# Four graph layers in one kernel: edge numbers from one scan over the picked rows, the score mask made on VectorE, leaky ReLU ahead of the mask, and a new order

## The chip, the cores and the metric

One Trainium2 chip, all 8 cores. Each core works on its own 2 of the 16 samples and holds all weights and the whole adjacency matrix; nothing is exchanged between cores. The metric is the device time in microseconds (us) of the slowest core. Engines: PE (TensorE, matrix products; its weight loads are PEld), DVE (VectorE), ACT (ScalarE), POOL (GpSimd) and SP (SyncE, which issues most DMAs). Each works through its own queue in program order and waits on semaphores.

## The reference

`x` is 16 x 512 nodes x 128 features, `adj` is 512 x 512, positive on the diagonal and elsewhere with probability 0.0039. Four residual layers follow each other, each on `relu(layernorm(x))`. The first two matter here:

```python
# layer 0: graph attention, then a GIN and an MLP
h = x @ Wp + bp
scores = (h @ a_src)[:, :, None] + (h @ a_dst)[:, None, :]
scores = where(scores >= 0, scores, 0.2 * scores)
scores = where(A_final <= 0, finfo.min, scores)
attn = softmax(scores, axis=-1)
h_gat = relu(layernorm((attn * A_final) @ h))
z = relu(layernorm(((1 + eps) * h_gat + A_final @ h_gat) @ W1 + b1))
out = relu(z @ W2 + b2 + h_gat)

# layer 1: the i-th edge in row-major order gets e[i]; every edge from the 128th on gets the last one
m = adj > 0
idx = cumsum(m.reshape(-1).astype(int32)) - 1
A = softmax(where(m, e[0][idx].reshape(adj.shape), -9e15), axis=1)
out = (A * eye) @ (x @ W[0]) + (A * (1 - eye)) @ (x @ W[1]) + bias
```

Layer 2 is a Chebyshev convolution with the normalised Laplacian of `adj`, layer 3 a pairwise attention. They are computed as before.

## The kernel before, in words

The 512 nodes lie as 4 tiles (`t`) of 128 partitions; the two samples of a core are `q` = 0 and 1. Everything stays on the chip after the loads. Each engine has a written list of steps in `ORDER` (lines 37 to 73): a name such as `scores.0` calls that engine's `step("scores", 0)`, a name without a number calls `prepare`. The lists alone set the order, and semaphores tie the engines together. PE works in fp32 for most products (two passes each), with adjacency-like matrices in pairs of fp16.

Layer 0 for sample q, in steps: `x_turn` (PE transposes, ACT copies to `s_fT`, L464), `score_cols` (L1156) and `score_rows` (L1151) on PE give the source and destination terms, `project` (L1116, L1123) gives `h`. DVE `scores` adds the mask to the row term from PSUM and takes the running maximum (L835, into `s_t`), ACT `scores` adds the source term and applies the leaky ReLU (L480, `s_t` to `s_e`), DVE `negmax` and `negmax2` (L842, L846) turn the maximum of the unshifted scores into that of the leaky ones, ACT `exp` (L486) sums on the way. PE `weigh` transposes (L1174), DVE `weigh` multiplies by the adjacency (L852), PE `heads` (L1181) multiplies by `h`. Then `heads_stats`, `heads_gain`, `heads_root`, `heads_shift` on DVE, `gat_out` on ACT (L490, L491), `gin` on PE (L1129, L1130, L1133), `mlp_*` after it; `mlp_apply` is ACT's L468.

Beside it the attention of layer 1 is prepared: DVE `edges` compares the adjacency with 0 (L587, one instruction), `count` scans each of four tiles along its rows (L592), PE `edge_starts` sums edges by column (L1057) and turns row counts into row starts, DVE `pick` and `pick_ends` mark which row holds which of the first 128 edges, DVE `number` multiplies counts by edges (L611), PE `picked` gathers the picked rows of `number`, DVE `one_hot` compares them with `first_col`. ACT `gat_mask` (L390) makes the score mask from `edge`. `edge_args`, `edge_max` and ACT `edge_exp` (L411) are the softmax over the picked edges; `late_*` handles edges past the 128th and rows that have none; `late_diag` is L737. PE `att_0` to `att_3` build `att_t`, which ACT copies out of PSUM; after it `l1_apply` (L447) and `l1_high` feed layer 1's products. ACT `gin_high` (L399) and `lap_scale` (L434) prepare other matrices. In layer 3, PE `l3_self.0`, `pair_rows.1` (L1262) and `pair_cols.1` follow ACT's copy `l3_turn.1` (L523), and `l3_early` is L1287.

## Time and profile before

| what | value |
|---|---|
| time, median of 2 runs | 110.93 us (110.71 to 111.15) |
| the profiled execution's own time | 110.9 us |
| its span, slowest core (core 6) | 109.2 us |
| spans of all cores | 108.4 to 109.2 us |
| busy in the span | PE 94.9, DVE 81.9, ACT 68.3, POOL 25.4 us |
| granted clock of PE, mean of the core | 0.937 (0.937 to 0.969 over the cores) |

The span runs from the first to the last instruction of a core; 1.7 us of the execution's 110.9 lie outside it. All times below are in core 6's span. A granted clock of 1.00 is 2.4 GHz, one of 0.50 is 1.2 GHz. An engine can be busy nearly all the time and still not set the end; the chain of waits tells which one does.

### The profile page before, as it was taken

How to read it: one execution, taken by the hardware profiler on the slowest of the kernel's cores; microseconds unless marked ns; L12 is line 12 of the kernel's file. 1: busy time of each engine (PE TensorE's matmuls, PEld its weight loads, DVE VectorE, ACT ScalarE, POOL GpSimd, SP SyncE). 2: the span in 40 equal slices, each digit the busy share in tenths (PEclk: the TensorE clock that was granted, in tenths of full speed). 3: DMA queues.
4: the chain of work that ended last, by engine and by line, in shares of the span. 5: the costliest groups of instructions: out<-in, count | busy, mean ns of one | idle time of the engine just before them, and what ended most of it. 6: DMA issues, size and time to landing. Idle time of an engine off the chain costs nothing.

```text
span 109.2 us, 2097 instructions; the slowest of 8 cores (108.4 to 109.2 us)
## 1 busy us (share of the span) xinstructions
PE 94.9 (87%) x697; PEld 71.7 (66%) x697; DVE 81.9 (75%) x346; ACT 68.3 (63%) x165; POOL 25.4 (23%) x32
## 2 busy tenths in 40 slices
PE   4993999999989689999795979999999979893980
PEld 1352859698978637366564557668977967693970
DVE  0069999999969999998848948865685637668861
ACT  3126899999999193577899791643543423579400
POOL 7400000079416040405990059200000000000000
PEclk9998555569999999999999999999999999999999
DMA  1989940000000000000000000000000000000005
GB/s 20 209 259 361 337 137 0 9 0 0 3 0 0 0 0 0 9 0 0 0 0 0 6 0 0 0 0 0 6 0 3 0 6 0 3 0 0 0 0 192
DMA packets 1460, 4.26 MB, mean 39 GB/s; under 512 B 293, under 2 KB 554, under 8 KB 1194
## 3 DMA queue, kind: packets, MB, share of 16 engines
q1 hardware_dynamic: 1162, 3.94, 11.3%
q10 hardware_dynamic: 288, 0.20, 0.9%
q8 instruction: 5, 0.08, 0.3%
q14 instruction: 5, 0.04, 0.1%
HBM read 3.61 MB, written 0.52 MB: 38 GB/s over the span
## 4 chain that ended last, share of the span: by engine, by line
PE 49%; DVE 25%; ACT 13%; DMA 6%; issue 3%; SPq 0%; ACTq 0%; DVEq 0%
PE bank L1123 11%; DMA x_all<-x 6%; PE bank L1138 4%; PE bank L1287 4%; PE bank L1151 4%; PE bank L1181 3%; PE bank L1246 3%; ACT att_t L421 3%; PE bank L1156 3%; PE bank L1129 2%; PE bank L1133 2%; PE bank L1130 2%; DVE s_t L891 2%; DVE g_pt L852 2%; DVE g_y L876 2%
## 5 line engine op out<-in xcount | busy, mean ns | idle before, releaser
L1123 PE MATMUL bank<-w,s_e 128*128 128x128 f32 x80 | 10.8, 280 | 1.1 <-ACT s_e L523 0.7
L1123 PEld LDWEIGHTS bank<-w,s_e 128*128 128x128 f32 x80 | 9.9, 191 | 2.2 <-ACT s_e L523 0.9
L319 POOL TENSOR_TENSOR gin_t<-adj_t,gin_t 128x1024 f16<-128x1024 f32 x2 | 4.6, 2294 | 18.5 <-ACT gin_t L399 18.5
L1019 PE MATMUL bank<-ones 128*128 128x512 f16 x17 | 6.4, 563 | 1.6 <-POOL eps_col L287 1.6
L1181 PE MATMUL bank<-s_h,g_pt 128*128 128x128 f32 x64 | 7.7, 278 | 0.0
L1181 PEld LDWEIGHTS bank<-s_h,g_pt 128*128 128x128 f32 x64 | 7.3, 192 | 0.2
L348 POOL TENSOR_TENSOR lap_t<-lap_f,lap_t 128x1024 f16<-128x1024 f32 x2 | 4.7, 2354 | 6.6 <-ACT lap_t L441 6.6
L1019 PEld LDWEIGHTS bank<-ones 128*128 128x128 f16 x17 | 2.3, 138 | 5.3 <-issue 3.5
L338 POOL TENSOR_TENSOR lap_f<-lap_s,deg_row 128x1024 f32<-128x1024 f32 x2 | 4.7, 2354 | 4.3 <-ACT deg_row L438 4.3
L486 ACT ACTIVATE s_e<-s_e,s_s 128x512 f32<-128x512 f32 x8 | 5.7, 711 | 0.0
L773 DVE BATCH_NORM_STATS2 s_stats<-x_all 128x6 f32<-128x128 f32 x8 | 1.7, 280 | 5.0 <-DMA x_all<-x 5.0
L1287 PE MATMUL bank<-s_e,s_t 128*128 128x128 f32 x32 | 4.0, 279 | 1.7 <-DVE s_e L997 1.7
L852 DVE TENSOR_TENSOR g_pt<-bank,adj_t 128x512 f32<-128x512 f32 x8 | 4.9, 679 | 0.2 <-PE bank L1174 0.2
L480 ACT ACTIVATE s_e<-s_t,s_s 128x512 f32<-128x512 f32 x8 | 5.1, 711 | 0.0
L835 DVE CUSTOM_DVE_ANT_0 s_t<-bank,gat_mask 128x512 f32<-128x512 f32 x8 | 5.0, 688 | 0.0
L1174 PE MATMUL bank<-ident,s_e 128*128 128x128 f32 x32 | 4.2, 274 | 0.8 <-DVE g_pt L852 0.8
L1287 PEld LDWEIGHTS bank<-s_e,s_t 128*128 128x128 f32 x32 | 3.7, 192 | 1.8 <-issue 1.8
L1138 PE MATMUL bank<-ident,g_pt 128*128 128x128 f32 x24 | 3.7, 275 | 1.1 <-ACT g_pt L447 1.1
L592 DVE TENSOR_TENSOR_SCAN count<-edge 128x512 f16<-128x512 f16 x4 | 4.6, 1193 | 0.0
L421 ACT ACTIVATE att_t<-bank 128x512 f16<-128x512 f32 x8 | 4.3, 600 | 0.3 <-PE bank L1100 0.3
L1156 PEld LDWEIGHTS bank<-score_w,s_fT 128*128 128x128 f32 x16 | 3.6, 328 | 1.4 <-issue 1.4
L361 POOL TENSOR_TENSOR s_e<-g_hg,s_e 128x512 f16<-128x512 f32 x2 | 2.3, 1156 | 9.2 <-ACT g_hg L491 9.2
(294 smaller groups left out, 278.1 us busy)
## 6 DMA issues: line engine op xcount, KB each, us to landing
adj_n<-adj_rows SPq DMA_DIRECT2D x1, 1024.0 KB, 9.2
adj_t<-adj_cols SPq DMA_DIRECT2D x1, 1024.0 KB, 11.7
w<-weights SPq DMA_DIRECT2D x1, 576.0 KB, 12.2
x_all<-x SPq DMA_DIRECT2D x2, 256.0 KB, 5.4
out<-x_all SPq DMA_DIRECT2D x2, 256.0 KB, 2.0
w<-weights ACTq DMA_DIRECT2D x1, 192.0 KB, 6.4
rows<-vectors SPq DMA_DIRECT2D x1, 192.0 KB, 8.4
cols<-columns ACTq DMA_DIRECT2D x1, 4.0 KB, 4.7
```

Source lines behind the costliest of these rows:

```text
L338: pool.tensor_tensor(lap_f[:, h], lap_s[:, h], deg_row[:].unsqueeze(1).broadcast_to([P, TH, N]), ALU.mult).then_inc(S["lap_made"], 1)
L421: act.activation(att_t[:, part, j], att_bank[part][:], ACT.Copy).then_inc(S["att_read"], 1)
L480: act.activation(s_e[:, q, t], s_t[:, q, t], ACT.Prelu, bias=s_s[:, q, 0, t:t + 1], alpha=0.2).then_inc(S["s_lrelu"], 1)
L486: act.activation(s_e[:, q, t], s_e[:, q, t], ACT.Exp, bias=s_s[:, q, 4, t:t + 1], accum_out=s_s[:, q, 5, t:t + 1]).then_inc(S["s_exp"], 1)
L835: dve.tensor_tensor_reduce(out=s_t[:, q, t], in0=bank_b[q][:], in1=gat_mask[:, t], scale=1.0, scalar=FLOAT_MIN, op0=ALU.add, op1=ALU.max, ...
L852: dve.tensor_tensor(g_pt[:, q, :, t * P:(t + 1) * P], tiled(weigh_bank[q][t][:]), adj_t[:, :, t * P:(t + 1) * P], ALU.mult).then_inc(S["g_ ...
L1019: pe.matmul(prep0[:], ones16[:], ones16[:].unsqueeze(1).broadcast_to([P, T, P]), start=True, stop=True)
L1123: ins = pe.matmul(b[:, c], f[:, c], m, start=(first and t == 0), stop=(last and t == T - 1))
L1138: ins = pe.transpose(b[:, t * P:(t + 1) * P], src[:, t], ident[:])
L1156: ins = pe.matmul(bank_c[q][:, t:t + 1], s_fT[:, q, t * P:(t + 1) * P], score_w[:, S_SRC:S_SRC + 1], start=True, stop=True)
L1181: ins = pe.matmul(bank_a[q][:, t * P:(t + 1) * P], g_pt[:, q, j, t * P:(t + 1) * P], s_h1[:, q, j], start=(j == 0), stop=(j == T - 1))
L1287: pe.matmul(bank_b[q][:, c], p_e[:, q, j, c], p_g[:, q, j], start=False, stop=False)
```

## The change

- DVE `edges` becomes four instructions, one for each tile, that also sum each row's edges (`accum_out`); the four scans `count`, `row_counts` and the product `number` go. `count16` casts the row counts for PE.
- PE `picked` gathers rows of `edge` itself. DVE then numbers only the gathered 128 rows: `ordinal`, `cap`, one scan `number` (512 columns, reading PSUM), and `one_hot` becomes a product of a comparison with the gathered edges.
- `late_edges` no longer needs edge numbers: `late_from` and `late_from2` go, `late_rows` and `late_share` come.
- `gat_mask` moves from ACT to DVE: four comparisons straight from the adjacency, written as fp32.
- ACT `scores` reads PSUM, adds the source term and applies the leaky ReLU (`s_t`); DVE `scores` adds the mask after it, both inputs in SBUF (`s_e`); `negmax2` goes.
- All four lists of `ORDER` are new.

```diff
-        s_root.0 gin_eye s_root.1 x_apply.0 x_apply.1 x_turn.0 degrees x_turn.1 gat_mask scores.0 gin_high
+        s_root.0 s_root.1 x_apply.0 gin_eye x_turn.0 x_apply.1 degrees scores.0 x_turn.1 project.0 gin_high
...
             pool.memset(minus[:], -1.0)
-            pool.memset(least[:], FLOAT_MIN)
...
+            pool.affine_select(out=not_last[:], in_=ones[:, 0:1], pattern=[[0, 1]], compare_op=ALU.is_gt,
+                               fill=0.0, base=E - 1, channel_multiplier=-1)
...
-                if name == "gat_mask":
-
-                    act.wait_ge(S["edges"], 1)
-                    act.wait_ge(S["consts"], 2)
-                    for t in range(T):
-                        act.activation(gat_mask[:, t], edge[:, t], ACT.Identity, scale=-FLOAT_MIN,
-                                       bias=least[:]).then_inc(S["gat_masked"], 1)
-                elif name == "gin_eye":
+                if name == "gin_eye":
...
                     act.wait_ge(S["s_src"], q + 1)
-                    for t in range(T):
-                        act.wait_ge(S["s_max"], T * q + t + 1)
-                        act.activation(s_e[:, q, t], s_t[:, q, t], ACT.Prelu, bias=s_s[:, q, 0, t:t + 1],
+                    act.wait_ge(S["s_rows"], q + 1)
+                    for t in range(T):
+                        act.activation(s_t[:, q, t], bank_b[q][:], ACT.Prelu, bias=s_s[:, q, 0, t:t + 1],
...
-                    dve.tensor_scalar(edge[:], adj_n[:], 0.0, None, ALU.is_gt).then_inc(S["edges"], 1)
-                elif name == "count":
-
-                    dve.wait_ge(S["edges"], 1)
-                    for t in range(T):
-                        ins = dve.tensor_tensor_scan(count[:, t], edge[:, t], edge[:, t], 0.0, ALU.add, ALU.max)
-                    ins.then_inc(S["edge_counts"], 1)
...
+                    for t in range(T):
+                        ins = dve.tensor_scalar(edge[:, t], adj_n[:, t], 0.0, None, ALU.is_gt, ALU.add,
+                                                accum_out=small[:, K_CNT, t:t + 1])
+                        ins.then_inc(S["edges"], 1)
+                elif name == "gat_mask":
+
+                    dve.wait_ge(S["adj_n_loaded"], 16)
+                    for t in range(T):
+                        dve.tensor_scalar(gat_mask[:, t], adj_n[:, t], 0.0, FLOAT_MIN, ALU.is_le,
+                                          ALU.mult).then_inc(S["gat_masked"], 1)
+                elif name == "count16":
+                    dve.wait_ge(S["edges"], T)
+                    dve.tensor_copy(count16[:], small[:, K_CNT]).then_inc(S["edge_counts"], 1)
...
-                elif name == "number":
-
-                    dve.wait_ge(S["edge_counts"], 1)
-                    dve.tensor_tensor(number[:], count[:], edge[:], ALU.mult).then_inc(S["numbers"], 1)
...
                     for t in range(T):
-                        ins = dve.tensor_scalar(late_edge[:, t], number[:, t], float(E),
-                                                small[:, K_T, t:t + 1], ALU.subtract, ALU.is_gt)
+                        ins = dve.tensor_scalar(late_edge[:, t], edge[:, t], small[:, K_EMPTY, t:t + 1], None,
+                                                ALU.max)
...
+                elif name == "cap":
+                    after("ordinal")
+                    done(dve.tensor_tensor(cap[:], ordinal[:], not_last[:], ALU.add), "cap")
+                elif name == "number":
+
+
+                    after("cap")
+                    done(dve.tensor_tensor_scan(number[:], prep1[:], cap[:].broadcast_to([P, N]), 0.0, ALU.add,
+                                                ALU.min), "number")
                 elif name == "one_hot":
 
-                    after("first_col")
-                    dve.tensor_scalar(one_hot[:], prep1[:], first_col[:], None, ALU.is_equal).then_inc(S["one_hots"], 1)
+                    after("number")
+                    dve.scalar_tensor_tensor(out=one_hot[:], in0=number[:], scalar=ordinal[:], in1=prep1[:],
+                                             op0=ALU.is_equal, op1=ALU.mult).then_inc(S["one_hots"], 1)
...
-                    dve.wait_ge(S["s_rows"], q + 1)
                     for t in range(T):
                         dve.wait_ge(S["gat_masked"], t + 1)
-                        dve.tensor_tensor_reduce(out=s_t[:, q, t], in0=bank_b[q][:], in1=gat_mask[:, t], scale=1.0,
+                        dve.wait_ge(S["s_lrelu"], T * q + t + 1)
+                        dve.tensor_tensor_reduce(out=s_e[:, q, t], in0=s_t[:, q, t], in1=gat_mask[:, t], scale=1.0,
                                                  scalar=FLOAT_MIN, op0=ALU.add, op1=ALU.max,
...
-                        ins = pe.matmul(prep1[:], pick_t[:, t], number[:, t], start=(t == 0), stop=(t == T - 1))
+                        ins = pe.matmul(prep1[:], pick_t[:, t], edge[:, t], start=(t == 0), stop=(t == T - 1))
```

Where the order changes matter most, piece by piece. PE, from the first transposes of layer 0 to the transposes of the weights (`weigh.0`), before (`s_y` is the input of `x_turn`, `score_w` with `s_fT` the score products, L1116 and L1123 `project`, L1045 `pair_weights`):

```order
L1138 MATMUL bank<-ident,s_y 128x128 x8
L1156 MATMUL bank<-score_w,s_fT 128x1 x4
L1151 MATMUL bank<-s_fT,score_w 128x512
L1156 MATMUL bank<-score_w,s_fT 128x1 x4
L1057 MATMUL bank<-ones,edge 128x1 x16
...
L1151 MATMUL bank<-s_fT,score_w 128x512
L1116 MATMUL bank<-bias_hl,bias_pick 128x512
L1123 MATMUL bank<-w,s_fT 128x128 x4
```

And now:

```order
L1135 MATMUL bank<-ident,s_y 128x128 x4
L1153 MATMUL bank<-score_w,s_fT 128x1 x4
L1055 MATMUL bank<-ones,edge 128x1 x16
...
L1148 MATMUL bank<-s_fT,score_w 128x512
L1135 MATMUL bank<-ident,s_y 128x128 x4
L1113 MATMUL bank<-bias_hl,bias_pick 128x512
L1120 MATMUL bank<-w,s_fT 128x128 x4
```

Sample 1's transposes, its score columns and its score rows moved behind sample 0's; the column counts over `edge` come before sample 0's score rows. Nothing was added ahead of `weigh.0`.

ACT, from the exponentials of sample 1 (`exp.1`) to `gat_out.0` (`s_e<-s_t` and `g_hg<-s_t`), before:

```order
L486 ACTIVATE s_e,s_s<-s_e,s_s 128x512 x4
L428 ACTIVATE gin_t<-gin_diag 128x4x128
L434 ACTIVATE lap_s<-adj_t,small 128x512 x4
L381 ACTIVATE g_rstd<-g_rstd,eps_col 128x4
L382 ACTIVATE g_rstd<-g_rstd 128x4
L490 ACTIVATE s_e<-s_t 128x512
L491 ACTIVATE g_hg<-s_t 128x512
L411 ACTIVATE edge_w,small<-edge_w,small 128x128 x4
```

And now:

```order
L480 ACTIVATE s_e,s_s<-s_e,s_s 128x512 x4
L423 ACTIVATE gin_t<-gin_diag 128x4x128
L383 ACTIVATE g_rstd<-g_rstd,eps_col 128x4
L384 ACTIVATE g_rstd<-g_rstd 128x4
L406 ACTIVATE edge_w,small<-edge_w,small 128x128 x4
L408 ACTIVATE small<-small 128x4
L429 ACTIVATE lap_s<-adj_t,small 128x512 x4
L484 ACTIVATE s_e<-s_t 128x512
```

The exponentials of the picked edges (`edge_w`) moved from behind `gat_out.0` to ahead of it, and the scaling of the Laplacian (`lap_s`) stands behind them.

DVE, around the product with the adjacency for sample 0 (`weigh.0`, `g_pt`), before:

```order
L611 TENSOR_TENSOR number<-count,edge 128x2048
L835 ISA s_t,s_s<-bank,gat_mask 128x512
L835 ISA s_s 128x1
...
L852 TENSOR_TENSOR g_pt<-bank,adj_t 128x4x128 x4
L842 SCALAR_TENSOR_TENSOR s_s<-s_s 128x4
L666 TENSOR_TENSOR small<-small 128x4
```

And now:

```order
L850 TENSOR_TENSOR g_pt<-bank,adj_t 128x4x128 x4
L839 ISA s_e,s_s<-s_t,gat_mask 128x512
L839 ISA s_s 128x1
...
L854 RECIPROCAL g_s<-s_s 128x4
L845 TENSOR_SCALAR s_s<-s_s 128x4
L777 BN_STATS g_stats<-bank 128x6 x4
```

Sample 1's masked scores moved from ahead of `weigh.0` to behind it. Ahead of it stand now the softmax arguments of the picked edges (`edge_args`, `edge_max`).

## Rows read from the trace of the kernel before

**Rows 1.** The page: span of the slowest core, and the chain by engine

```profile
span 109.2 us, 2097 instructions; the slowest of 8 cores (108.4 to 109.2 us)
...
PE 49%; DVE 25%; ACT 13%; DMA 6%; issue 3%; SPq 0%; ACTq 0%; DVEq 0%
```

**Rows 2.** Busy time by stretch, core 6: stretch, PE, PEld, DVE, ACT, POOL, PEclk, DMA

```profile
23.00:24.00 1.00, 1.00 (x8) 1.00 (x7) 1.00 (x4) 1.00 (x4) 1.00 (x1) 0.52 0.00 0
...
65.30:109.20 43.90, 37.89 (x343) 31.57 (x343) 28.73 (x116) 18.93 (x53) 3.50 (x2) 1.00 0.04 13
```

**Rows 3.** The chain in order of time, PE from 10.7 us: start, us, what

```profile
10.72 2.02 PE bank L1138 x8
12.73 1.68 PE bank L1156 x8
14.42 1.92 PE bank L1151 x2
...
17.83 0.43 PE bank L1057 x16
...
20.87 1.71 PE bank L1123 x8
22.57 0.43 PE bank L1045 x2
...
24.31 0.89 PE bank L1123 x8
...
27.21 3.73 PE bank L1181 x32
```

**Rows 4.** Timeline of DVE: start, us, instruction, idle before it

```profile
12.29 4.55 DVE L592 TENSOR_TENSOR_SCAN count<-edge 128x512 f16<-128x512 f16 x4
...
21.85 1.22 DVE L611 TENSOR_TENSOR number<-count,edge 128x2048 f16<-128x2048 f16 x1
...
25.74 2.48 DVE L852 TENSOR_TENSOR g_pt<-bank,adj_t 128x512 f32<-128x512 f32 x4 [0.23 <-PE bank L1174]
...
49.01 1.28 DVE L737 TENSOR_TENSOR late_dhl<-ident,late_w 128x512 f16<-128x512 f16 x2
```

**Rows 5.** Groups of DVE and ACT by line and shape: busy us, mean ns

```profile
L835 DVE CUSTOM_DVE_ANT_0 s_t<-bank,gat_mask 128x512 f32<-128x512 f32 x8 | 5.0, 688 | 0.0
...
L963 DVE CUSTOM_DVE_ANT_0 s_t<-s_e,pair_mask 128x256 f32<-128x256 f32 x8 | 2.9, 422 | 1.6 <-ACT s_e L526 1.6
...
L587 DVE TENSOR_SCALAR edge<-adj_n 128x2048 f16<-128x2048 f32 x1 | 1.2, 1221 | 0.0
...
L421 ACT ACTIVATE att_t<-bank 128x512 f16<-128x512 f32 x8 | 4.3, 600 | 0.3 <-PE bank L1100 0.3
...
L411 ACT ACTIVATE edge_w<-edge_w,small 128x128 f32<-128x128 f32 x4 | 1.6, 390 | 0.2 <-DVE small L690 0.2
```

**Rows 6.** Timeline of ACT: start, us, instruction, idle before it

```profile
15.74 2.55 ACT L390 ACTIVATE gat_mask<-edge,least 128x512 f32<-128x512 f16 x4
...
20.65 1.89 ACT L399 ACTIVATE gin_t<-adj_t 128x2048 f16<-128x2048 f32 x1
...
28.86 0.71 ACT L486 ACTIVATE s_e<-s_e,s_s 128x512 f32<-128x512 f32 x1
...
32.21 2.55 ACT L434 ACTIVATE lap_s<-adj_t,small 128x512 f32<-128x512 f32 x4
...
37.91 0.63 ACT L490 ACTIVATE s_e<-s_t 128x512 f16<-128x512 f32 x1 [2.62 <-DVE s_t L891]
...
48.22 1.51 ACT L468 ACTIVATE s_e<-bank,f_rstd 128x128 f32<-128x128 f32 x4
...
58.80 0.88 ACT L447 ACTIVATE g_pt<-x_all,m_rstd 128x128 f32<-128x128 f32 x2
```

**Rows 7.** Timeline of layer 3's second half, ACT and PE

```profile
94.16 0.60 ACT L523 ACTIVATE s_e<-bank 128x512 f32<-128x512 f32 x1 [0.33 <-PE bank L1138]
...
100.38 2.02 PE L1287 MATMUL bank<-s_e,s_t 128*128 128x128 f32 x16 [1.65 <-DVE s_e L997]
```

127 lines of the change are left out of this document (59 added, 68 removed).

## Prediction

> **What bounds the kernel now.** I read four views in this order. The page first: its chain goes 49% through PE, 25% through DVE and 13% through ACT, over a span of 109.2 us [rows 1]. So no single engine is the bound; the stages have different ones. Then the busy time by stretch: from 65.3 us to the end PE works 37.9 of 43.9 us at the full clock [rows 2], and the steps there are hardly touched. What this change can move lies ahead of 65.3 us, apart from a small piece in layer 3. Third, the chain in order of time: from 10.7 us on it runs through PE for some 20 us [rows 3]. The reader should compare two rows of the same work there: `project.0` took 1.71 us, `project.1` 0.89. PE ran at half clock (1.2 GHz) after the load stage and came back to 2.4 GHz just before 24 us, where the granted clock of one microsecond is still 0.52 [rows 2, 3]. Last, the timelines of DVE and ACT beside it: DVE scans for 4.55 us, and starts `weigh.0` at 25.74 us, only 0.23 us after its input allowed it [rows 4]; ACT has no gap until it waits 2.62 us ahead of `gat_out.0` at 37.91 [rows 6]. Three engines are full together in the first 30 us, PE leading by a few tenths. Freeing DVE and ACT there is worth what PE lets through.
>
> **The change part by part.** DVE loses the scans (4.55) and the product (1.22) [rows 4], with four small instructions some 6.2 us. It gains: `edges` in four pieces that sum. The compare without a sum took 1.22 us for all 2048 columns; with a sum the nearest row is the masked maximum, 688 ns for 512 columns [rows 5]. So between 1.2 and 2.8 us; I take 2.4, near the upper row, as that is the one that also writes an accumulator. `gat_mask`: the same compare of 2048 columns, four times started: 1.2 to 1.5 us, I take 1.4. `number`: one tile's scan, 4.55 / 4 = 1.14 us [rows 4]; from PSUM it may cost 0.7 more, if reading adds a pass, or nothing; I take 1.15. `one_hot`, `late_edges` and five small ones come out even to 0.2 us. Net: DVE has some 2.7 us less to do, ACT 2.55 us (its mask [rows 6]).
>
> The masked maximum now reads two fp32 tiles from SBUF. The trace has that form: 422 ns for 256 columns with both inputs in SBUF, against 688 ns for 512 with one in PSUM [rows 5]; the difference, 266 ns for 256 columns, is one column in 1.04 ns, so the second SBUF input costs nothing. I leave it at 688; the bound above, if the new pair were slower after all, is 8 x 0.53 = 4.3 us on DVE. The Trainium skill says the opposite (Vector Engine (DVE) Microarchitecture Reference, "Points that are easy to get wrong"): two SBUF sources that aren't bf16 halve the throughput of such an instruction. By it the 256 columns should have taken 0.27 us longer than they did; this trace disagrees, and I go by the trace.
>
> PE up to `weigh.0` has the same work in a new order. On core 6, from the rows of the chain: `x_turn.0` alone (1.0, half of 2.02) starts at about 10.5 and ends 11.5; then a new gap of 0.7 while ACT copies (0.6, as its copy of this size [rows 7]), which `x_turn.1` hid before; `score_cols.0` 1.7 to 13.9; column counts 0.5 to 14.4 (`edges`, started at 11.0, is done by 13.4: hidden, by 0.5); `score_rows.0` 1.9 to 16.3; `x_turn.1` 1.0, `project.0` 2.1, `pair_weights` 1.5 to 21.0; `score_cols.1` 1.5 at half clock. If the clock comes back where it did, near 24, `project.1` and `score_rows.1` end at 25.4. But the order now puts the wide products (score rows, transposes, project, pair weights) in one row from 14.4 to 21, where before the narrow column products and counts stood between them. Before it rose, PE had been without narrow products since about 18.5. I therefore expect it back at 20 to 21 on most cores; the four steps after it then cost 0.3, 1.1, 1.1 and 1.0 us, and `weigh.0` begins at T = 24.0, between 22.8 (ACT's first exponential is ready at 22.7) and 25.4. Before it was 25.2, and DVE took it up at 25.74.
>
> ACT: `scores.0` starts with the score rows at 16.3 and costs 2.55 (four tiles, as [rows 6]), two copies 1.2, `gin_high` 1.9: `exp.0` at 22.0, 1.1 us earlier than before. DVE's `scores.0` stands behind `edges`, the mask and the picks, and ends at 21.2, `negmax.0` at 21.9: hidden by 0.1 us only; each 0.1 that `edges` costs more comes on top of `exp.0`, but PE doesn't ask for it before T.
>
> From T on: DVE `weigh.0` T + 0.6 to T + 3.1 (2.48 [rows 4]), `scores.1` four times 0.62 (5.0 / 8 [rows 5]) to T + 5.6, `negmax.1` T + 5.8. That is the price of the move of `scores.1` behind `weigh.0`: `exp.1` starts at 29.8 instead of 28.86 [rows 6], and ends at 32.6. Then ACT does `gin_diag` and `heads_root.0` (1.1), `edge_exp` (1.6 [rows 5] and 0.2) and `lap_scale` (2.55), so `gat_out.0` starts at 38.1. Queued behind `exp.1` are thus DVE's `edge_sum`, which waits for `edge_exp` until 35.6, and behind it on DVE `heads_root.0` and `heads_shift.0`, ready 37.4. Before `gat_out.0` was at 37.91: +0.2 us here. The 2.62 us of idle time before it are the cover, and they are used up.
>
> Then it turns: DVE has `edge_args`, `edge_max` and their small followers (1.5 us) no longer between `heads_shift.0` and `heads_shift.1`, so `gin.1` starts some 1.4 us earlier. The scan `number` comes in behind it, hidden while PE makes `mlp_in.0`. `mlp_apply.0` starts at 46.5 instead of 48.22 [rows 6]: -1.7. `late_diag`, 1.28 us [rows 4], now stands behind sample 1's root and ends near 51.4 instead of 50.3, so `att_0` is later by 1.1; but PE does `mlp_out.0` and ACT `mlp_apply.1` meanwhile, which stood between the attention tiles before. ACT's `mlp_apply.1` ends at 52.5; after it come the eight copies of the tiles (4.3 [rows 5]), `mlp_turn.1` and a root (1.1, estimated from copies of 0.6), so `l1_apply.0` starts at 57.9 instead of 58.80 [rows 6]: -0.9. The stretch after it keeps that.
>
> Layer 3: `l3_self.0` no longer stands ahead of `pair_rows.1`. PE's wait of 1.65 us before `l3_early` [rows 7] takes it in. Worth 0 to 0.9; but `pair_rows.1` also waits for ACT's copy, which runs from 94.16 to 94.76 [rows 7] and lay mostly beside `l3_self.0`: I take 0.2.
>
> Sum: span 109.2 - 0.9 - 0.2 = 108.1; with the 1.7 us outside the span (110.9 the profiled execution), 109.8. The median of the runs shown is 110.93, the same within 0.1.
>
> **The rivals.**
> *Clock back late, slower.* If the clock returns no earlier than 24 us, T is 25.4, everything behind moves by 1.4: `exp.1` ends at 34.0, `gat_out.0` starts at 39.5, and the end is at 109.8 + 1.4 = 111.2. It decides from T above 25.1 on, where the 1.1 us won in the middle are eaten. For it: the slowest core counts, and the copy gap of 0.7 us is new. Against it: the wide products stand closer. In a sentence of the Trainium skill (TensorE: Matmul & The Clock Gate, "PE-mode transpose") transposes do not count as PE activity for the clock; by that, `x_turn.1` would be a hole in the row, and this rival the likelier; no row here settles it.
> *Clock back early and ACT never waits.* If it is back by 18 us, T is 22.8, DVE's `scores.1` runs at ACT's heels, `exp.1` starts at 28.9, `gat_out.0` at 37.1 and the end moves 1.0 further: 108.8.
> *DVE was the bound all along.* Its scans and product alone hold 5.8 of the first 24 us [rows 4]; if its net 2.7 us came off the path whole, with the 0.2 of layer 3: 108.0. Against it: PE holds the chain from 10.7 to 30.9 us [rows 3].
> *The masked maximum halves its rate* with two SBUF inputs. Of the 4.3 us on DVE half stands on the path (`scores.1`): 109.8 + 2.1 = 111.9. Against it the rows of two SBUF inputs.
>
> **How the numbers follow.** Forecast 109.8 with 0.51; late clock 111.2 with 0.21; early clock 108.8 with 0.15; DVE 108.0 with 0.09; halved rate 111.9 with 0.04. The range for 8 in 10 is 108.4 to 111.4: it takes in the early and the late clock. Its lower end also covers `edges` at 1.2 us, its upper end `number` at 1.85 and `edges` at 2.8. Faster or slower by over 2% (below 108.7 or above 113.1), about what a measurement of this kernel can tell from no change: the DVE case and nearly half of the early clock give 0.17, the halved rate with a late clock 0.03.
>
> **What would show it.** In the profile after: `edge` four times near 0.6 us; the fp32 masked maximum at 690 ns; PE's first transposes of `weigh.0` at 24 us with the clock at 1.00 from 20 to 21; no idle time of ACT ahead of `gat_out.0` near 38; `mlp_apply.0` near 46.5; `l1_apply.0` near 57.9; PE idle before `l3_early` nearly gone. I am wrong if `weigh.0` begins after 25 us on the slowest core, or if ACT or DVE waits anew between 38 and 58 us.

## The result: 5% slower, and where the time went

| | before | after |
|---|---|---|
| median | 111.34 us (110.71 to 111.82, 10 runs) | 116.85 us (116.61 to 117.18, 11 runs) |
| profiled execution: its time, its span | 110.9, 109.2 us | 117.03, 115.3 us |
| ratio | | 1.050, 95% interval 1.047 to 1.053 |

Medians are over all runs of a kernel; the ratio leaves out those in which some cores ran slower throughout at a lower clock. The forecast was 109.8 us, with "slower by over 2%" at 0.03. The page of the profile after has the chain shared out nearly as before [rows 1]: the engines' shares don't tell what happened.

```profile
span 115.3 us, 2100 instructions; the slowest of 8 cores (112.8 to 115.3 us)
PE 94.4 (82%) x697; PEld 71.0 (62%) x697; DVE 85.9 (75%) x352; ACT 65.9 (57%) x161; POOL 25.7 (22%) x32
```

One number is odd. DVE has less to do by design, and is busy 85.9 us instead of 81.9. The groups by line say which instruction it is: `edge_max` (L643) takes 1470 ns, though it is unchanged and took 284 ns in the kernel before (L655 there, shown first).

```profile
L655 DVE CUSTOM_DVE_ANT_0 edge_w<-pick_neg,rows 128x128 f32<-128x128 f32 x4 | 0.9, 284 | 0.0
```

```profile
L643 DVE CUSTOM_DVE_ANT_0 edge_w<-pick_neg,rows 128x128 f32<-128x128 f32 x4 | 5.7, 1470 | 0.0
...
L839 DVE CUSTOM_DVE_ANT_0 s_e<-s_t,gat_mask 128x512 f32<-128x512 f32 x8 | 5.0, 684 | 0.0
...
L583 DVE TENSOR_SCALAR_CACHE_REDUCE edge<-adj_n 128x512 f16<-128x512 f32 x4 | 2.5, 684 | 1.2 <-DMA adj_n<-adj_rows 1.2
```

The timelines of DVE and of POOL on core 7, one under the other, show what it waits for.

```profile
22.58 0.94 DVE L643 CUSTOM_DVE_ANT_0 edge_w<-pick_neg,rows 128x128 f32<-128x128 f32 x1
...
23.46 2.21 DVE L643 CUSTOM_DVE_ANT_0 edge_w<-pick_neg,rows 128x128 f32<-128x128 f32 x1
...
25.59 2.20 DVE L643 CUSTOM_DVE_ANT_0 edge_w<-pick_neg,rows 128x128 f32<-128x128 f32 x1
...
27.72 0.53 DVE L643 CUSTOM_DVE_ANT_0 edge_w<-pick_neg,rows 128x128 f32<-128x128 f32 x1
...
28.19 2.64 DVE L850 TENSOR_TENSOR g_pt<-bank,adj_t 128x512 f32<-128x512 f32 x4
...
62.20 0.51 DVE L791 SCALAR_TENSOR_TENSOR m_rstd<-m_mv,m_rstd 128x4 f32<-128x4 f32 x1 [1.90 <-ACT m_rstd L384]
...
62.94 1.12 DVE L797 SCALAR_TENSOR_TENSOR m_rstd<-m_rstd 128x4 f32<-128x4 f32 x1
```

```profile
22.34 1.04 POOL L316 TENSOR_TENSOR deg_diag<-ident,small 128x512 f32<-128x512 f32 x1 [18.11 <-DVE small L797]
23.34 4.31 POOL L321 TENSOR_TENSOR gin_t<-adj_t,gin_t 128x1024 f16<-128x1024 f32 x2
27.61 0.50 POOL L355 TENSOR_TENSOR w_l1d<-w 128x128 f32<-128x128 f32 x1
28.07 0.50 POOL L356 TENSOR_TENSOR w_l2d<-w 128x128 f32<-128x128 f32 x1
```

POOL's instructions end at about 23.4, 25.5, 27.6 and 28.1, and each `edge_max` ends just behind one of them: it gets one turn between two. The other seven cores show the same: 1.57 us as the median of the four, 2.21 as the longest. `weigh.0` (L850), which has one of its inputs in PSUM, runs beside POOL at nearly its old pace (2.64 us, 2.48 [rows 4]). This waiting lies inside the instruction, not in front of it, so DVE counts as busy and no idle time names POOL. Taking the 4.8 us of `edge_max`, 1.3 of `m_root.0` and 0.8 of a step beside `gin_fix` off the 85.9 leaves 79.0. The 81.9 before hold some 1.2 us of such waits themselves (small steps from 52.17 us on, in `f_root.1` above all), so the work itself became less by somewhat under 2 us.

What follows is in the rows of PE and of the clock, on the same core.

```profile
22.67 1.98 PE L1171 MATMUL bank<-ident,s_e 128*128 128x128 f32 x12 [0.62 <-ACT s_e L480]
29.01 1.08 PE L1171 MATMUL bank<-ident,s_e 128*128 128x128 f32 x4 [4.37 <-DVE g_pt L850]
29.89 6.12 PE L1178 MATMUL bank<-s_h,g_pt 128*128 128x128 f32 x32
...
71.10 1.16 PE L1120 MATMUL bank<-w,s_t 128*128 128x128 f32 x8 [0.57 <-ACT s_t L501]
```

```profile
17.00:18.00 1.00, 1.00 (x8) 1.00 (x7) 1.00 (x6) 1.00 (x3) 0.00 (x0) 0.59 0.03 8
18.00:19.00 1.00, 1.00 (x12) 1.00 (x10) 1.00 (x4) 1.00 (x3) 0.00 (x0) 1.00 0.00 0
...
26.00:28.00 2.00, 0.00 (x0) 0.00 (x0) 2.00 (x3) 1.42 (x3) 2.00 (x2) 1.00 0.00 0
28.00:30.00 2.00, 0.99 (x5) 1.02 (x6) 2.00 (x5) 0.00 (x0) 2.00 (x4) 0.51 0.00 0
30.00:34.00 4.00, 4.00 (x21) 4.00 (x21) 3.40 (x12) 0.49 (x1) 0.15 (x1) 0.50 0.00 0
...
71.10:115.30 44.20, 37.98 (x343) 31.50 (x343) 28.34 (x112) 18.75 (x52) 3.44 (x2) 1.00 0.04 13
```

PE began `weigh.0` early, at 22.67, and then waited 4.37 us for DVE. Its granted clock, back at full by 18 us, fell to half again, and `heads.0` took 6.12 us instead of 3.84. The clock fell so on all eight cores, to between 0.50 and 0.70 from 30 to 34 us. ACT's timeline passes both on.

```profile
33.51 0.72 ACT L480 ACTIVATE s_e<-s_e,s_s 128x512 f32<-128x512 f32 x1 [6.08 <-DVE s_s L845]
...
44.00 0.63 ACT L484 ACTIVATE s_e<-s_t 128x512 f16<-128x512 f32 x1 [0.92 <-DVE s_t L889]
...
52.95 1.51 ACT L463 ACTIVATE s_e<-bank,f_rstd 128x128 f32<-128x128 f32 x4 [0.15 <-DVE f_rstd L808]
...
64.40 0.87 ACT L442 ACTIVATE g_pt<-x_all,m_rstd 128x128 f32<-128x128 f32 x2
```

Against before [rows 6], `gat_out.0` is 6.1 us late, `mlp_apply.0` 4.7 and `l1_apply.0` 5.6; from 71.10 us on the rest takes 44.2 us (43.9 before [rows 2]).

### The profile page after: what moved, and what is told of

It reads as the page before. It is cut to its first block, busy times and chain, and to the rows that moved or that the text cites. A ratio compares the mean times of both kernels' runs of the same rounds, so it can differ in the third digit from the quotient of the medians.

```text
span 115.3 us, 2100 instructions; the slowest of 8 cores (112.8 to 115.3 us)
## 1 busy us (share of the span) xinstructions
PE 94.4 (82%) x697; PEld 71.0 (62%) x697; DVE 85.9 (75%) x352; ACT 65.9 (57%) x161; POOL 25.7 (22%) x32
## 4 chain that ended last, share of the span: by engine, by line
PE 48%; DVE 26%; ACT 11%; DMA 8%; issue 4%; SPq 1%; DVEq 0%; ACTq 0%
PE bank L1120 11%; DMA adj_n<-adj_rows 8%; PE bank L1178 5%; DVE edge_w L643 5%; PE bank L1126 4%; PE bank L1130 4%; PE bank L1127 4%; PE bank L1284 3%; PE bank L1243 3%; DVE g_pt L850 2%; DVE edge L583 2%; PE bank L1135 2%; ACT att_t L416 2%; ACT s_t L529 2%; DVE s_e L839 2%
## 5 line engine op out<-in xcount | busy, mean ns | idle before, releaser
L1171 PE MATMUL bank<-ident,s_e 128*128 128x128 f32 x32 | 5.1, 297 | 6.1 <-DVE g_pt L850 5.5
L1178 PE MATMUL bank<-s_h,g_pt 128*128 128x128 f32 x64 | 10.0, 330 | 0.0
L1178 PEld LDWEIGHTS bank<-s_h,g_pt 128*128 128x128 f32 x64 | 9.8, 245 | 0.1
L1171 PEld LDWEIGHTS bank<-ident,s_e 128*128 128x128 f32 x32 | 3.8, 150 | 8.0 <-issue 5.9
L475 ACT ACTIVATE s_t<-bank,s_s 128x512 f32<-128x512 f32 x8 | 4.8, 683 | 1.8 <-PE bank L1148 1.8
L643 DVE CUSTOM_DVE_ANT_0 edge_w<-pick_neg,rows 128x128 f32<-128x128 f32 x4 | 5.7, 1470 | 0.0
L850 DVE TENSOR_TENSOR g_pt<-bank,adj_t 128x512 f32<-128x512 f32 x8 | 5.0, 679 | 0.1
L316 POOL TENSOR_TENSOR deg_diag<-ident,small 128x512 f32<-128x512 f32 x1 | 1.0, 1040 | 18.1 <-DVE small L797 18.1
L839 DVE CUSTOM_DVE_ANT_0 s_e<-s_t,gat_mask 128x512 f32<-128x512 f32 x8 | 5.0, 684 | 0.0
L1113 PE MATMUL bank<-bias_hl,bias_pick 128*128 128x512 f16 x10 | 4.0, 403 | 0.8 <-ACT s_e L488 0.8
```

The lines of the kernel that those rows point to most:

```text
L643: ins = dve.tensor_tensor_reduce(out=edge_w[:, t], in0=pick_neg[:, t], in1=rows[:, R_E], scale=1.0, scalar=FLOAT_MIN, op0=ALU.add, op1=ALU ...
L839: dve.tensor_tensor_reduce(out=s_e[:, q, t], in0=s_t[:, q, t], in1=gat_mask[:, t], scale=1.0, scalar=FLOAT_MIN, op0=ALU.add, op1=ALU.max, ...
L850: dve.tensor_tensor(g_pt[:, q, :, t * P:(t + 1) * P], tiled(weigh_bank[q][t][:]), adj_t[:, :, t * P:(t + 1) * P], ALU.mult).then_inc(S["g_ ...
L1171: ins = pe.transpose(weigh_bank[q][t][:, j * P:(j + 1) * P], s_e[:, q, t, j * P:(j + 1) * P], ident[:])
L1178: ins = pe.matmul(bank_a[q][:, t * P:(t + 1) * P], g_pt[:, q, j, t * P:(t + 1) * P], s_h1[:, q, j], start=(j == 0), stop=(j == T - 1))
```

## The experiments

Theory A: a DVE instruction that reads both inputs from SBUF waits for POOL's instruction beside it; PE starves behind it; its clock falls. Rivals: B, `edge_max` is slow by itself or by its place; C, the order of the steps costs the time; D, the clock's fall is covered. Each ratio is to the kernel before, run beside it on the same chip.

### Is it POOL, and what does the clock cost?

**Second input from PSUM** (`max_psum`).

```diff
+                    done(dve.tensor_copy(prep1[:, 272:272 + E], rows[:, R_E]), "row_e")
+                    after("row_e")
-                        ... in0=pick_neg[:, t], in1=rows[:, R_E],
+                        ... in0=pick_neg[:, t], in1=prep1[:, 272:272 + E],
```

> Made from the changed kernel, whose edge_max takes 1470 ns for each of four instructions where the kernel before has 284 ns. The row of e is copied into PSUM once (some 0.2 us more on VectorE), and edge_max takes its second input from there; the order of every engine stays. Theory A (a VectorE instruction with two inputs from SBUF waits until the GpSimd instruction beside it has ended, and gets one turn between two of them): edge_max 0.3 us each, 1.2 in all, so weigh.0 begins on VectorE at about 24 us (28.2 in the changed kernel); the masked maxima of sample 1, which have two SBUF inputs themselves and come right behind, then stand beside GpSimd until 30.2 and lose 1 to 2 us; TensorE waits about 0.5 us in weigh.0 and keeps its clock; time 110 to 112.5 (116.85 for the changed kernel, 111.3 for the one before). Theory B (edge_max is slow by itself, or by where it stands in the order, whatever GpSimd does): still over 1 us each, time within 0.5 of 116.9. Theory C (what costs is the order itself: scores.1 behind weigh.0, edge_exp and lap_scale ahead of gat_out.0 on ScalarE): edge_max may become short, but gat_out.0 still begins after 42 us and the time stays over 115.

114.27 us, ratio 1.027 (1.021 to 1.032). `edge_max` took 0.28 us each with POOL just as busy beside it, and `weigh.0` began at 23.99. Its place in the order doesn't make it slow, and the strong form of C (time over 115) is out. As this edit also changes the instruction, that POOL decides is left to the next run. The masked maxima of sample 1 (two SBUF inputs) took 1.85, 0.93, 0.93 and 0.87 us, a step of 4 columns behind them 1.10. The time came out 1.8 us above the upper end of what A expected: PE then waited 2.8 us before `weigh.1`, and its clock fell there.

**POOL at rest** (`pool_late`): GpSimd's list as `gin_diag layer_weights gin_low0 gin_low1 gin_fix deg_diag ...`.

```diff
                     pool.wait_ge(S["gin_high"], 1)
+                    pool.wait_ge(S["s_max"], 2 * T)
```

> Made from the changed kernel; VectorE, ScalarE and TensorE keep their orders and instructions. GpSimd alone is moved: gin_diag and layer_weights first (they wait for loads only), and gin_low0 waits until the masked maxima of sample 1 are done; deg_diag stands behind gin_fix. Theory A: with GpSimd at rest from about 18 us until then, edge_max 0.28 us each (1470 ns in the changed kernel), weigh.0 at about 24 us on VectorE, the masked maxima of sample 1 0.69 each without a gap, exp.1 by 29.8; gin_low from 28.5 to 33, with no two-input work of VectorE beside it but the heads' small steps; time 109.5 to 112, some 5 us below the changed kernel. Theory B (slow by itself or by its place on VectorE): edge_max over 1 us each, time within 0.5 of 116.9. Theory C (order of the steps): edge_max short, time over 115.

115.18 us, 1.032 (1.026 to 1.038). No instruction of DVE was changed or moved, and `edge_max` took 0.29 us each. So POOL alone decides it, and B is out. The time missed A's 109.5 to 112: a step of 4 columns (L763) now took 1.88 us beside `gin_low`, another 0.51, and PE waited 2.3 us in `weigh.1`. The stall had moved, and not only to a later step. `gin_diag` now stood at 16.74 us beside the comparisons `ge` of `pick`, which read one SBUF input and took 2.37 us on the profiled core 3 instead of 0.87; the other cores have such waits there too, so DVE's `scores.0` began at 19.4 to 20.5 us over the eight cores (18.3 to 19.0 in the changed kernel), and PE waited 0.7 to 1.8 us before `weigh.0`.

```profile
24.79 0.29 DVE L644 CUSTOM_DVE_ANT_0 edge_w<-pick_neg,rows 128x128 f32<-128x128 f32 x1
```

```profile
31.28 4.22 POOL L322 TENSOR_TENSOR gin_t<-adj_t,gin_t 128x1024 f16<-128x1024 f32 x2 [11.88 <-DVE s_s L840]
```

The time by itself is what C had said (over 115); these waits speak for the moved stall, and `quiet` below settles it.

**PE kept at work** (`warm_pe`).

```diff
+WARM_WEIGH = 40
...
+                        if t == T - 1 and q == 0:
+                            for _ in range(WARM_WEIGH):
+                                pe.matmul(prep0[:, 64:288], ones16[:], ones16[:, 0:112].unsqueeze(1).broadcast_to(
+                                    [P, 2, 112]), start=True, stop=True)
                         if t == T - 1:
                             pe.wait_ge(S["g_weighed"], T * q + 1)
```

> Made from the changed kernel. TensorE runs 40 matmuls of 224 columns into an unused part of a bank where it waits 4.4 us in weigh.0 of sample 0 (about 3.7 us at full clock), so that it isn't idle there; the edge_max of VectorE and its wait stay. Theory A with the clock as a second loss: edge_max still 1470 ns each, weigh.0 on VectorE still at 28.2; the granted clock stays at 1.0 from 25 to 35 us (it was 0.50 to 0.56 from 28 to 35); heads.0 takes 3.8 to 4.2 us instead of 6.1, and the time falls by 1.8 to 2.6 to about 114.7. Theory D (the clock's fall lies beside other waits and costs nothing): the clock stays up, the time stays within 0.5 of 116.9. Theory B or C says nothing of the clock, but needs the whole 5.5 us for itself: no change.

114.81 us, 1.030 (1.026 to 1.034): 2.0 us below the changed kernel's 116.85, as expected. The windows show the clock at 1.00 where it was 0.51, and `heads.0` its old length.

```profile
28.00:30.00 2.00, 1.76 (x17) 1.36 (x14) 2.00 (x7) 0.00 (x0) 2.00 (x5) 1.00 0.00 0
```

```profile
30.03 3.84 PE L1183 MATMUL bank<-s_h,g_pt 128*128 128x128 f32 x32
```

So 2.0 of the 5.5 us lost are the clock's; D falls.

**The reverse test** (`before_early_max`), on the kernel before: `pick_ends edge_args edge_max` moved up behind `negmax2.0`.

```diff
-        x_shift.1 x_apply.1 edges biases count bias_low score_src.0 row_counts scores.0 empty_rows score_src.1
-        row_starts negmax.0 degrees row_ends pick negmax2.0 late_0 number scores.1 weigh.0 negmax.1 late_1
+        ... row_starts negmax.0 degrees row_ends pick negmax2.0 pick_ends edge_args edge_max late_0 number
+        scores.1 weigh.0 negmax.1 late_1 ...
```

> The reverse test, made from the kernel before: pick_ends, edge_args and edge_max are moved on VectorE from 28.9 and 36.4 to 38.7 us up to behind negmax2.0, so that edge_max stands beside gin_low0 and its neighbours on GpSimd (22.6 to 28.4 us); nothing else is changed. Their own work is 1.14 + 0.42 + 0.94 = 2.5 us, moved, not added. Theory A: edge_max takes over 1 us each, since each waits for a GpSimd instruction (22.62 2.45, 25.03 1.28, 26.26 2.14), ends at about 28.5, and scores.1 and weigh.0 come 4 to 5 us later than the 22.98 and 25.74 they have now; the clock falls again; time 114 to 118 (before 111.3). Theory B for a slow form in the changed kernel alone: edge_max 0.28 each, weigh.0 2.5 us late, part of it given back later, time 111.5 to 113.5. Theory B for the place in the order alone reads like A in the time, but then edge_max's ends don't fall on the ends of GpSimd's instructions.

120.45 us, 1.082 (1.076 to 1.087): more than A's 114 to 118. DVE and POOL:

```profile
23.28 2.25 DVE L650 TENSOR_SCALAR pick_neg<-pick_t 128x512 f32<-128x512 f16 x1
...
25.56 1.24 DVE L655 CUSTOM_DVE_ANT_0 edge_w<-pick_neg,rows 128x128 f32<-128x128 f32 x1
...
26.74 2.19 DVE L655 CUSTOM_DVE_ANT_0 edge_w<-pick_neg,rows 128x128 f32<-128x128 f32 x1
...
28.86 0.28 DVE L655 CUSTOM_DVE_ANT_0 edge_w<-pick_neg,rows 128x128 f32<-128x128 f32 x1
```

```profile
22.91 2.33 POOL L319 TENSOR_TENSOR gin_t<-adj_t,gin_t 128x1024 f16<-128x1024 f32 x1 [18.78 <-ACT gin_t L399]
25.20 1.45 POOL L325 TENSOR_TENSOR gin_diag<-gin_eye,adj_t 128x512 f32<-128x512 f32 x1
26.62 2.16 POOL L319 TENSOR_TENSOR gin_t<-adj_t,gin_t 128x1024 f16<-128x1024 f32 x1
```

The ends fall on POOL's ends (25.2, 26.6, 28.8), and as soon as POOL is done the instruction takes 0.28 us. `pick_neg`, with one SBUF input only, waited as well: 2.25 us instead of 0.42. PE then waited 7.6 us, and its clock stayed at half until 38 us; I had left that second loss small. Mechanism A is shown from both sides: the same instruction is short or long in either kernel, by what POOL does beside it.

### Can it be arranged away?

**Two new orders** (`psum_order`, `behind_order`). Both start `gin_low` as soon as `gin_high` is there and put the rest of POOL later; the first also keeps the row of e in PSUM, the second puts `edge_max` behind `negmax.1` and, on ACT, `heads_root.0` ahead of `gin_diag`.

```diff
-        deg_diag gin_low0 gin_low1 layer_weights gin_diag gin_fix gat_low.0 gat_low.1 lap0 lap1 lap_eye lap_low0
+        gin_low0 gin_low1 gin_diag gin_fix deg_diag gat_low.0 gat_low.1 layer_weights lap0 lap1 lap_eye lap_low0
...
                     pool.wait_ge(S["gin_eye"], 1)
+                    pool.wait_ge(S["s_max"], 2 * T)      # behind_order: e_negmax, 1
```

> Made from the run with the row of e in PSUM (114.27 us), where edge_max fell to 0.28 us each, but the masked maxima of sample 1, with both inputs in SBUF, stood beside GpSimd from 26.4 to 30.7 (1.85, 0.93, 0.93, 0.87 us instead of 0.69) and VectorE's next small step took 1.10. Added: GpSimd starts gin_low0 and gin_low1 as soon as gin_high is there, puts deg_diag behind gin_fix and layer_weights behind gat_low.1, and gin_diag waits for the masked maxima of sample 1. Theory A: gin_low ends at about 27.1, only the first masked maximum waits (0.7 us), exp.1 begins at 29.8 (31.95 in that run), the clock stays up through weigh.1, gat_out.0 at 38; time 109.8 to 111.5, within 1% of the kernel before, 5 to 7 us below the changed kernel. If the stalls beside GpSimd were only part of the loss and the order (theory C) the rest: exp.1 early, but the time still over 113.

> Made from the changed kernel, no copy to PSUM. VectorE: edge_max behind negmax.1, nothing else moved. GpSimd: gin_low0, gin_low1 first, gin_diag waits until edge_negmax is done, deg_diag behind gin_fix, layer_weights behind gat_low.1. ScalarE: its gin_diag behind heads_root.0. Theory A: weigh.0 at about 22.9 on VectorE (28.2), masked maxima of sample 1 from 25.4, the first waits for the end of gin_low1 at 27.1 and the rest take 0.69 each, exp.1 at 29.5; edge_max 0.28 each with nothing beside it on GpSimd; time 109.5 to 111.5. Theory B (edge_max slow by itself): still 1.4 us each, then 3.5 to 4.7 us late behind negmax.1, time 114 or more. Theory C: time over 113 although edge_max is short.

117.95 us, 1.062 (1.059 to 1.066), and 114.99 us, 1.037 (1.034 to 1.040). Both expectations fell, by one cause. With `deg_diag` gone from its front, POOL's first `gin_low` started at 21.4 instead of 23.3, on top of `degrees`. DVE, first kernel:

```profile
21.42 2.11 DVE L794 SCALAR_TENSOR_TENSOR small<-small 128x4 f32<-128x4 f32 x1
23.57 2.05 DVE L797 SCALAR_TENSOR_TENSOR small<-small 128x4 f32<-128x4 f32 x1
```

Two steps of 4 columns (0.16 us of work) waited 4 us: the wait doesn't scale with the instruction that waits. The cores of the second kernel show what such a wait costs by itself and what the clock adds. On core 1 `gin_low` started late (23.64) and no DVE step met it: span 110.2 us. Core 2 had both waits (2.07 and 1.98 us), but its clock stayed at 1.00 from 21 to 46 us: 110.7. Core 5 had both waits, and its clock was at 0.50 from 28 to 32 us and again from 43 to 46: 114.5. So most of the 4.3 us between cores 1 and 5 hang on the clock and not on the 4 us of waiting.

**POOL in pieces** (`pool_pieces`): the changed kernel with `gin_low` in 16 instructions of 128 columns.

```diff
-                    pool.tensor_tensor(gin_t[:, 1, h], adj_t[:, h], gin_t[:, 0, h], ALU.subtract).then_inc(
-                        S["gin_low"], 1)
+                    for t in range(h.start, h.stop):
+                        for c in range(4):
+                            s = slice(c * P, (c + 1) * P)
+                            ins = pool.tensor_tensor(gin_t[:, 1, t, s], adj_t[:, t, s], gin_t[:, 0, t, s],
+                                                     ALU.subtract)
+                    ins.then_inc(S["gin_low"], 1)
```

> Made from the changed kernel: GpSimd's gin_low0 and gin_low1, two instructions of 2.15 us, are cut into 16 of 128 columns (about 0.27 to 0.4 us each); orders and all else stay. If a two-input VectorE instruction waits for exactly one GpSimd instruction and then gets its turn (theory A), edge_max takes 0.94 (behind deg_diag, as now) and then 0.4 to 0.6 each instead of 2.2, ends at about 24.5 to 25 us (28.2), and the masked maxima of sample 1 lose 0.3 to 0.4 each instead of none; TensorE's wait in weigh.0 shrinks from 4.4 to under 1.5 us and its clock stays; time 111 to 114. If VectorE were shut out for as long as GpSimd has work at all (theory A'), edge_max still ends at about 28 us or later, time 116 to 118. Theory B: no change, 116.9.

112.68 us, 1.016 (1.013 to 1.020), as A expected. `edge_max` waited for short pieces only:

```profile
22.50 0.94 DVE L647 CUSTOM_DVE_ANT_0 edge_w<-pick_neg,rows 128x128 f32<-128x128 f32 x1
...
23.37 0.51 DVE L647 CUSTOM_DVE_ANT_0 edge_w<-pick_neg,rows 128x128 f32<-128x128 f32 x1
```

A cut that changes no work and no order gave back some 4 of the 5.5 us. The clock's part is in that: on the profiled core 7 it stayed at 1.00 from 20 to 60 us, and PE waited 0.94 us in `weigh.0` instead of 4.37. POOL pays for it: the 16 pieces took 8.21 us, the two whole instructions 4.31.

**More pieces** (`all_pieces`, `psum_pieces`, `before_pieces`): `gin_diag` and `deg_diag` in 4, `lap0` and `lap1` in 8 pieces, POOL's order as in `psum_order`; the second also with the row of e in PSUM; the third only the cuts, in the kernel before.

```diff
+                    for t in range(T):
+                        ins = pool.tensor_tensor(gin_diag[:, t], gin_eye[:], adj_t[:, t, t * P:(t + 1) * P], ALU.add)
```

> Made from the run with gin_low in 16 pieces (112.68 us, the kernel before 110.95 beside it). There TensorE still waited 0.94 us in weigh.0, three small steps of VectorE took 0.46, 1.20 (beside gin_diag, 1.26 on GpSimd) and, in m_root.0 beside lap0 and lap1 (2.5 each), 0.51 and 1.12 us. Added: gin_diag and deg_diag in 4 pieces each, lap0 and lap1 in 8 of 256 columns, deg_diag behind gin_fix and layer_weights behind gat_low.1 on GpSimd. Theory A: gin_low now starts when gin_high is done, at 21.3, and its pieces stand beside the steps of degrees too, 0.4 more for each of two or three of them (they took 2.11 and 2.05 when gin_low was whole); 0.9 to 1.2 us come back from m_root.0 and the step beside gin_diag; time 111.0 to 112.7. If the small steps of m_root.0 aren't on the path, nothing comes back there and the time stays at 112.7 or above.

> The same as the run beside it, and edge_max takes the row of e from PSUM (copied once, 0.28 us). Theory A: edge_max 0.28 each beside the pieces instead of 0.5 each, which is 0.6 to 0.9 us on VectorE ahead of weigh.0, less 0.3 for the copy; TensorE's wait in weigh.0 under 0.7 us; time 0.2 to 0.8 below the run beside it, 110.5 to 112.2.

> A control on the kernel before: its GpSimd instructions cut the same way (gin_low 16, gin_diag 4, deg_diag 4, lap 8 pieces), no order changed. Its masked maxima read PSUM and its edge_max stands at 37.8 us with no GpSimd work beside it, so theory A sees only small steps in the way: f_root.1's three steps at 52.17 (0.57, 0.38, 0.38 us instead of 0.16). It gains 0 to 0.7 us, and may lose as much where the pieces' own overhead makes gin_fix or lap later: 0.99 to 1.005 times the kernel before. A gain of 1% or more would say that pieces help whatever the order, and that the changed kernel's gain by them isn't all its own.

113.10 us, 1.018 (1.014 to 1.023); 114.00, 1.027 (1.022 to 1.031); 113.31, 1.018 (1.012 to 1.024). All three ranges were missed, all upwards (for `all_pieces`, 112.7 or above had been named for the case that the small steps of `m_root.0` aren't on the path). The control says that the gain of `pool_pieces` is no general gift of short instructions: the kernel before lost 1.8% by being cut. The first masked maximum of sample 1 in `psum_pieces`, on core 2 and on core 4, and POOL on core 4:

```profile
25.80 0.72 DVE L850 CUSTOM_DVE_ANT_0 s_e<-s_t,gat_mask 128x512 f32<-128x512 f32 x1
...
26.80 3.16 DVE L850 CUSTOM_DVE_ANT_0 s_e<-s_t,gat_mask 128x512 f32<-128x512 f32 x1
```

```profile
27.71 1.70 POOL L334 TENSOR_TENSOR gin_diag<-gin_eye,adj_t 128x128 f32<-128x128 f32 x4
```

On core 4 DVE got no turn at all between the last pieces of `gin_low` and the four of `gin_diag`; it ran when POOL had nothing left, at 29.4. Core 0 shows the same 3.16, the six others 0.71 to 0.73. The control has it too: a step of 4 columns took 3.01 us through eight pieces (27.7 to 30.7). So "one turn between two instructions", which held in the changed kernel, is no rule; with short pieces it can fail on single cores, and the slowest core counts.

**Only PSUM reads beside POOL** (`quiet`): whole instructions; `late_3 degrees late_4 edge_max` behind `negmax.1`, `gin_low0` waits for `negmax.0`, `gin_diag` for `edge_negmax`; POOL's list as in `psum_order`, ACT's as in `behind_order`. **And the Laplacian earlier** (`quiet_lap`): the same, and `deg_row` on ACT behind `mlp_apply.0`.

```diff
-        degrees score_src.1 late_4 pair_weights edge_max weigh.0 scores.1 recip.0 negmax.1 heads_stats.0
+        score_src.1 pair_weights weigh.0 scores.1 recip.0 negmax.1 late_3 degrees late_4 edge_max heads_stats.0
...
                     pool.wait_ge(S["gin_high"], 1)
+                    pool.wait_ge(S["s_negmax"], 1)
```

> Made from the changed kernel, instructions whole. VectorE: between negmax.0 and weigh.0 only steps that read PSUM are left (score_src.1, pair_weights); late_3, degrees, late_4 and edge_max go behind negmax.1. GpSimd: gin_low0 waits for negmax.0, gin_low0 and gin_low1 come first, gin_diag waits for edge_negmax, deg_diag stands behind gin_fix, layer_weights behind gat_low.1. ScalarE: its gin_diag behind heads_root.0. So gin_low (4.2 us) stands beside PSUM work alone. Theory A: no VectorE instruction over 0.7 us from 21 to 30 us but the first masked maximum of sample 1 on some cores (up to 0.5 more); weigh.0 at 22.8 to 23.2, masked maxima at 25.4, exp.1 by 29, gat_out.0 at 37.5 to 38.5; time 110.3 to 112, against 114.99 where two steps of degrees took 2.1 us each. Theory C (order of the steps costs it): over 113.

> The same as the run beside it, and deg_row is moved on ScalarE from behind mlp_turn.0 to behind mlp_apply.0, some 2.4 us earlier, where the engine has short waits. Theory A, second place: in the changed kernel lap0 and lap1 on GpSimd (57.66 to 62.7) stand beside m_root.0 on VectorE, whose steps of 4 columns took 0.51 and 1.12 instead of 0.16; in the kernel before they end at 57.6, before m_root.0 begins. With lap 2 us earlier those two steps take under 0.4 together, l1_apply.0 begins 0.8 to 1.3 us earlier, and the time is 0.6 to 1.3 below the run beside it: 109.3 to 111, at or below the kernel before. Rival: TensorE or ScalarE ends l1_apply.0's wait anyway, time within 0.3 of the run beside it.

`quiet`: 112.19 us, 1.004 (1.000 to 1.007), 0.2 us above the range that A gave, and level with the kernel before. From 21 to 30 us no DVE instruction of the profiled core waits for POOL, and C (over 113) is out: `scores.1` still stands behind `weigh.0`, and `edge_exp` and `lap_scale` ahead of `gat_out.0`. `quiet_lap`: 118.38 us, 1.062 (1.057 to 1.066), 6 us worse for one moved copy, where 0.6 to 1.3 less were expected. It took `lap0` and `lap1` off `m_root.0` and put them on `late_w_low` and `f_root.1`:

```profile
50.61 2.18 DVE L731 TENSOR_TENSOR late_w<-small,late_w 128x4 f16<-128x4 f32 x1
...
53.32 1.78 DVE L793 SCALAR_TENSOR_TENSOR f_rstd<-f_mv,f_rstd 128x4 f32<-128x4 f32 x1
```

```profile
50.42 4.65 POOL L342 TENSOR_TENSOR lap_f<-lap_s,deg_row 128x1024 f32<-128x1024 f32 x2 [3.14 <-ACT deg_row L435]
```

PE then waited 4.66 us for `late_dhl`, and its clock fell to 0.84 in the mean from 55 to 60 us. It is the changed kernel's fault once more, in another stage, by an edit on a third engine.

### Where is the forecast's gain?

**What remains in `quiet`** (`quiet_eye`, `quiet_warm`, `quiet_both`, and the control `before_warm`): `lap_eye` behind `m_root.0`; 14 matmuls of 224 columns before `gin.0`, where the clock of the profiled core 3 fell:

```profile
40.00:43.00 3.00, 3.00 (x8) 1.06 (x7) 2.83 (x16) 0.38 (x2) 0.86 (x1) 0.50 0.01 3
```

```diff
                     pool.wait_ge(S["lap_made"], 2)
+                    pool.wait_ge(S["m_nb"], 1)
...
+                    if q == 0:
+                        for _ in range(WARM_GIN):      # 14
+                            pe.matmul(bank_b[0][:, 0:224], ones16[:], ones16[:, 0:112].unsqueeze(1).broadcast_to(
+                                [P, 2, 112]), start=True, stop=True)
                     pe.wait_ge(S["gin_done"], 1)
```

> Made from the run with the stretch behind negmax.0 cleared (112.19 us). GpSimd's lap_eye (1.27 us, from 58.91) waits until m_root.0's end on VectorE. If the stall in m_root.0 is on the path: the third step takes 0.16 instead of 1.12 us, l1_apply.0 begins 0.9 us earlier, time 0.5 to 1.0 lower, 111.2 to 111.7. If TensorE and ScalarE set l1_apply.0's time anyway: no change within 0.3.

> Made from the same run. TensorE runs 14 matmuls of 224 columns (1.3 us) into bank_b of sample 0 where it waits 1.9 us before gin.0. If the clock's fall there (core 3: 0.50 from 40 to 43 us, gin.0 1.2 us longer, its span 1.6 us above the other cores' median of 109.6) sets the slowest core's time: no core's clock falls between 38 and 50, spans within 1 us of each other at 109.5 to 110, time 0.8 to 1.8 lower, 110.4 to 111.4. If other waits cover it: no change within 0.3.

> Both edits of the two runs beside it. If the two losses stand one behind the other they add: 1.3 to 2.8 below 112.2, 109.4 to 110.9, which is the forecast's size again, 0.98 to 1.0 times the kernel before. If they hide each other, the larger of the two alone.

> Control: the same 14 matmuls before gin.0 in the kernel before, where TensorE waits 1.33 us there and the clock didn't fall in its profile: no change within 0.3, or up to 0.4 slower where they end after g_hi comes (1.3 us of work in a wait of 1.33).

| run | us | ratio (interval) | spans of the cores |
|---|---|---|---|
| `quiet_eye` | 112.41 | 1.006 (1.003 to 1.009) | 108.7 to 110.8 |
| `quiet_warm` | 112.53 | 1.012 (1.007 to 1.016) | 108.9 to 110.0 |
| `quiet_both` | 112.16 | 1.008 (1.005 to 1.011) | 108.8 to 109.6 |
| `before_warm` | 111.47 | 1.000 (0.998 to 1.002) | 108.2 to 109.9 |

`quiet_eye` gave nothing: the wait left `m_root.0` and came back in the next step, DVE's half of `l1_apply.0` (1.57 us instead of 0.60). In `quiet_warm` the clock stayed at 1.00 on all cores between 36 and 44 us and the longest span fell from 111.2 to 110.0 between the two profiled executions. Over all undisturbed runs it fell less (medians 110.35 and 110.0), as `quiet`'s profiled execution was one of its longer ones. The time didn't fall at all: outside the span lie 2.5 us (112.46 less 110.0 in the profiled execution, the same in `quiet_both`; 2.1 to 2.8 over `quiet_warm`'s runs) where the other kernels have 1.7 to 1.9. `before_warm`, with the same 14 matmuls, has 1.7. Why those two have 0.8 more is open.

**The edges' steps back behind `heads_shift.0`** (`late_place`, and with `lap_eye` late `late_place_eye`), `edge_exp` on ACT behind `gat_out.0`, and `gin_diag` waits for `heads_var.0`. Against `quiet`:

```diff
-        pair_weights weigh.0 scores.1 recip.0 negmax.1 late_3 degrees late_4 edge_max heads_stats.0 recip2.0
-        heads_join.0 column_none edge_max2 heads_var.0 edge_negmax weigh.1 heads_gain.0 edge_sum heads_root.0
-        recip.1 edge_sum2 heads_shift.0 heads_stats.1 recip2.1 heads_join.1 ordinal heads_var.1 heads_gain.1
+        pair_weights weigh.0 scores.1 recip.0 negmax.1 degrees heads_stats.0 recip2.0 heads_join.0 column_none
+        heads_var.0 weigh.1 heads_gain.0 heads_root.0 recip.1 heads_shift.0 late_3 late_4 edge_max edge_max2
+        edge_negmax heads_stats.1 recip2.1 heads_join.1 ordinal heads_var.1 heads_gain.1 edge_sum heads_root.1
```

> Made from the run with the stretch cleared (112.19 us, 1.0038 times before). late_3, late_4, edge_max, edge_max2, edge_negmax go on VectorE behind heads_shift.0, as in the kernel before, edge_sum and edge_sum2 behind heads_gain.1 and heads_root.1, edge_exp on ScalarE behind gat_out.0; GpSimd's gin_diag waits for heads_var.0. If their place ahead of heads_shift.0 costs what the cheaper parts give: heads_stats.0 up to 0.8 us earlier and gat_out.0 1.5 to 2 us earlier than in that run (38.4), time 110.5 to 111.5, 0.99 to 1.0 times before. If VectorE is full from 36 to 47 us anyway, as in the kernel before, the steps cost as much behind heads_shift.0: time within 0.4 of 112.2.

> The same, and lap_eye waits until m_root.0's end. If l1_apply.0 hangs on m_root.0: 0.5 to 0.9 below the run beside it, 109.8 to 111. If as before (112.41 against 112.19) the stall only moves on to the next step of VectorE, 1.57 us for its half of l1_apply.0: within 0.3 of the run beside it.

115.43 us, 1.038 (1.033 to 1.043), and 115.99, 1.039 (1.034 to 1.045): both expectations fell. `gat_out.0` did come 1.6 us earlier than in `quiet` (36.81 against 38.45), but a step of 4 columns behind it waited 1.16 us for POOL again, `edge_exp` behind it held ACT's next copy, PE waited 1.99 us before `mlp_in.0`, and its clock fell:

```profile
44.00:48.00 4.00, 3.12 (x9) 1.02 (x9) 3.92 (x16) 1.66 (x4) 2.33 (x4) 0.50 0.00 0
```

The clock isn't the whole of it: on core 3 it stayed at 1.00 from 21 to 60 us, with the same waits, and the span is still 112.6 us. Moving the steps back costs some 3 us here and brings nothing. But a wait for POOL stands in this run too, so what their place costs by itself, and whether it used up the gain, isn't shown. No version here beats the kernel before; `quiet` comes closest.

## Why the prediction was wrong

- **The step that failed** is `edge_args` and `edge_max` (with their followers 1.5 us) placed ahead of `weigh.0` at their old cost, and DVE taken as ready for `weigh.0` at T + 0.6. I priced them by rows of an instruction that had nothing beside it, and looked at every queue but POOL's. Measured: 5.7 us for `edge_max` alone, so `weigh.0` at T + 5.5 (28.19 against T = 22.67). Without the 4.8 us of waiting it is T + 0.7. The rows were there to see: POOL is busy from 22.6 to 28.4 in the kernel before, and DVE's steps of 4 columns took 0.57 and 0.38 us there beside `lap0` and `layer_weights` instead of 0.16.

```profile
22.62 2.45 POOL L319 TENSOR_TENSOR gin_t<-adj_t,gin_t 128x1024 f16<-128x1024 f32 x1 [18.47 <-ACT gin_t L399]
25.03 1.28 POOL L325 TENSOR_TENSOR gin_diag<-gin_eye,adj_t 128x512 f32<-128x512 f32 x1
26.26 2.14 POOL L319 TENSOR_TENSOR gin_t<-adj_t,gin_t 128x1024 f16<-128x1024 f32 x1
```

```profile
52.17 0.57 DVE L787 SCALAR_TENSOR_TENSOR f_rstd<-f_mv,f_rstd 128x4 f32<-128x4 f32 x1 [0.66 <-ACT f_rstd L382]
```

- **The rule that I weighed** concerned the pace of two SBUF inputs (the Trainium skill, Vector Engine (DVE) Microarchitecture Reference, "Points that are easy to get wrong", states it of the form `S2S2D2_STT`), and the traces don't bear it out: the masked maximum took 684 ns for 512 columns, and a `scalar_tensor_tensor` of 128 fp32 columns 345 ns with both inputs in SBUF (L889), 341 with one in PSUM (L874). The rule that mattered is another: the Trainium skill (SBUF — State Buffer, "Who interferes with whom") says that a DVE instruction with two SBUF inputs contends with a GpSimd instruction that reads SBUF, that the ports they share are an exclusive lock, and that the order of issue decides who blocks. The traces here agree: 1470 ns against 284, each end just behind the end of POOL's instruction.
- **The range** failed for the same reason. It had no case in which an unchanged, moved instruction gets slower; the four rivals vary the clock, the pace or the engine that is the bound.
- **The clock back at 20 to 21, T = 24.0:** earlier, back at 18, T = 22.67 on core 7. The early clock was right about T. On the other cores it was back between 17 and 21 us, and `weigh.0` began at 22.5 to 23.5. The transposes of `x_turn.1` stood in that row (15.59 to 16.65) and the clock still came back; whether they count for it no run here shows. My reading of the row before was wrong in one point: PE was not without narrow products from 18.5 us to the rise, two of its products have a single column (L1047 and L1048, 23.22 to 24.08). So why the clock came back earlier isn't shown, and that the early case's T (22.8) came out is in part luck. That the clock could fall a second time was in no case; it cost 2.0 us (`warm_pe`).
- **`edges`, `gat_mask`, `number`, masked maximum:** 2.5, 1.43, 1.22 and 0.684 us against 2.4, 1.4, 1.15 and 0.688: right. `exp.0` at 21.71 against 22.0: right.
- **`exp.1` at 29.8, `gat_out.0` at 38.1:** 33.51 and 44.00. Two terms add up to the 5.9 us late at `gat_out.0`: 3.6 from `weigh.0` (28.19 against 24.6) and 2.3 from `heads.0` at half clock. The path differs from mine, though: ACT's own queue was to set `gat_out.0`, with no idle time, and it waited 0.92 us for DVE, which had lost 0.8 in the step beside `gin_fix`.
- **`mlp_apply.0` 8.4 us behind `gat_out.0`:** 8.95, against 10.31 before. The direction and most of the 1.9 us are right: with the edges' steps out of it, sample 1 follows closer.
- **`l1_apply.0` 11.4 us behind that:** 11.45, but with 1.3 us of `m_root.0` waiting for `lap1` and `lap_eye` in it; so that the number fits may be luck. `quiet_eye` doesn't show that they are on the path.
- **Layer 3, 0.2 us gained:** none. PE's wait before `l3_early` shrank from 1.65 [rows 7] to 0.76 us, and the stretch from 71.10 on took 0.3 longer.
- **The total gain of 1.1 us** stays unproven. With the waits arranged away the kernel is level with the old one (`quiet`, 1.004), and in `quiet_both` the longest span is 109.6 to 110.5 over its runs, where the runs of before beside it have 109.3 to 110.3. Which smaller term is missing wasn't found.

## What to carry to other kernels

Before moving a DVE step, lay POOL's timeline beside its new place: a DVE instruction that reads SBUF twice, and here also a comparison that reads it once, can wait there as long as POOL's instruction lasts or longer, whatever its own size, and the profile counts this as DVE's busy time. Look for an unchanged instruction whose mean grew. Put PSUM-reading steps beside POOL's long ones, and check after each such move where POOL's work has gone: several edits here only carried the wait to another step. Cutting POOL's work is a cheap first aid, not a cure, and an engine that starves PE may cost a second time through the clock.

## What the runs showed of the hardware

- A step of 4 columns (0.16 us) took up to 3.0 us beside POOL. Comparisons with one SBUF input waited too (`pick_neg`, fp16 to fp32, 2.25 instead of 0.42 in `before_early_max`; `ge`, fp32, 2.37 instead of 0.87 in `pool_late`). A copy from SBUF into PSUM didn't (0.28 us beside `deg_diag` in `max_psum`), nor did the statistics of layer 1 from SBUF (0.87 us beside `lap0` in the changed kernel, and as much with POOL at rest). With one input in PSUM, `weigh.0` lost 0.2 us at most (2.64 against 2.48).
- Who gets the next turn isn't fixed: between whole instructions DVE had one turn in the rows read here; in trains of pieces of 0.4 to 0.5 us it had one after each piece on most cores, and none for 2.5 us and more on others.
- Keeping PE at work with dummy matmuls where it waited 4.4 us held the clock and was worth 2.0 us of the kernel's time (`warm_pe`). In `behind_order` two cores with the same two waits differ by 3.8 us of span, one with its clock at 1.00, one with it at 0.50 from 28 to 32 and from 43 to 46 us.
